# Moving a buffer fill and routing the second expert layer in three parts

**Profile.** How to read it: one execution, slowest core, us unless ns; L and a number is a source line. 1 busy time by engine, 2 the same in 40 slices (tenths; PEclk the granted TensorE clock), 3 DMA queues, 4 the chain that set the end, 5 groups by cost and what they waited for, 6 DMA issues and landing times.

```text
span 224.2 us, 3570 instructions
## 1 busy us (share of the span) xinstructions
PE 138.5 (62%) x1003; PEld 123.2 (55%) x1003; DVE 112.6 (50%) x564; ACT 73.6 (33%) x231; POOL 94.1 (42%) x115
## 2 busy tenths in 40 slices
PE   0001529999990698096999984000009999999920
PEld 0000219999990698043777763000009999999910
DVE  1898802535473053056699679981001464646520
ACT  2028005353430232015677547040003535353400
POOL 8040177777000000588862031477720245555650
PEclk9999999999997589659999998555555999999985
DMA  4999369497999941111110000025538898896000
GB/s 133 309 366 310 114 249 328 147 365 248 251 295 296 398 153 47 37 47 35 50 37 0 1 3 1 24 95 226 199 114 271 303 339 266 281 339 248 4 3 0
DMA packets 28131, 38.85 MB, mean 173 GB/s; under 512 B 3380, under 2 KB 21721, under 8 KB 28112
## 3 DMA queue, kind: packets, MB, share of 16 engines
q1 hardware_dynamic: 23248, 31.83, 42.4%
q0 software_dynamic: 2752, 5.74, 9.1%
q10 hardware_dynamic: 2112, 1.05, 1.6%
HBM read 12.06 MB, written 9.25 MB: 95 GB/s over the span
## 4 chain that ended last, share of the span: by engine, by line
PE 51%; DVE 14%; POOL 13%; DMA 10%; issue 6%; SPq 2%; ACT 1%; POOLq 1%; DVEq 0%
PE bank L562 20%; PE bank L573 18%; POOL yin L357 5%; POOL sorted L368 5%; DMA spare<-blocks 3%; PE bank L544 3%; DVE norm L707 2%; POOL rs L343 2%; DMA rows<-in_L_attn_x 2%; PE bank L619 2%; DMA xin<-y,source 2%; PE bank L610 2%; PE bank L533 1%; DMA sorted<-rows,pos 1%; DVE stats L701 1%
## 5 line engine op out<-in xcount | busy, mean ns | idle before, releaser
L377 POOL DMA_INDIRECT out<-ybuf,xin x23 | 22.6, 983 | 30.9 <-DVE ybuf L998 26.3
L435 ACT ACTIVATE xt<-bank 128x128 f32<-128x128 f32 x46 | 13.1, 285 | 63.3 <-PE bank L544 61.6
L357 POOL DMA_INDIRECT yin<-sorted,pos x16 | 16.5, 1029 | 39.1 <-DMA sorted<-ybuf 35.2
L350 POOL DMA_INDIRECT xin<-y,source x23 | 22.2, 966 | 20.4 <-DVE source L916 13.7
L544 PE MATMUL bank<-ident,xin 128*128 128x128 f32 x46 | 13.8, 303 | 25.9 <-DMA xin<-sorted 20.3
L982 DVE TENSOR_SCALAR hid<-bank,blocks 128x128 f32<-128x128 f32 x32 | 9.0, 344 | 33.4 <-PE bank L562 32.7
L343 POOL TENSOR_TENSOR rs<-var,minus_half 128x2 f32<-128x2 f32 (+3 forms) x12 | 12.4, 1034 | 24.9 <-DVE var L719 24.7
L544 PEld LDWEIGHTS bank<-ident,xin 128*128 128x128 f32 x46 | 7.1, 154 | 26.6 <-DMA xin<-sorted 20.6
L562 PE MATMUL bank<-xt,blocks 128*128 128x128 f32 x128 | 20.2, 310 | 0.0
L412 ACT ACTIVATE rows<-rows,shift,rstd 128x128 f32<-128x128 f32 x32 | 12.6, 479 | 21.3 <-DVE shift L742 21.3
L562 PE MATMUL bank<-xt,spare 128*128 128x128 f32 x96 | 14.5, 301 | 7.6 <-DMA spare<-blocks 7.6
(11 more groups left out here) (168 smaller groups left out, 295.5 us busy)
## 6 DMA issues: line engine op xcount, KB each, us to landing
stage<-blocks SPq DMA_DIRECT2D x18, 578.0 KB, 3.9
spare<-blocks SPq DMA_DIRECT2D x12, 578.0 KB, 4.3
sorted<-empty_row SPq DMA_DIRECT2D x1, 2990.0 KB, 17.4
xin<-sorted SPq DMA_DIRECT2D x23, 130.0 KB, 3.2
blocks<-in_L_ffn_W SPq DMA_DIRECT2D x4, 512.0 KB, 8.0
blocks<-in_L_ffn_W SPq DMA_DIRECT2D x8, 256.0 KB, 7.8
sorted<-ybuf SPq DMA_DIRECT2D x23, 64.0 KB, 5.0
rows<-in_L_attn_x SPq DMA_DIRECT2D x4, 256.0 KB, 3.7
```

The source lines that it names most:

```text
L350: G.indirect_dma_start(xin[:, t % XIN, 0:D], None, y_d, bass.IndirectOffsetOnAxis(ap=source[:, t:t + 1].bitcast(U32), axis=0)).then_inc(xi ...
L357: G.indirect_dma_start(yin[:, j, :], None, sorted_d[0], bass.IndirectOffsetOnAxis(ap=pos[:, j:j + 1].bitcast(U32), axis=0)).then_inc(y_in[ ...
L377: G.indirect_dma_start(out_d.rearrange("b s d -> (b s) d"), bass.IndirectOffsetOnAxis(ap=xin[:, t % XIN, ID:ID + 1].bitcast(U32), axis=0), ...
L435: A.activation(xt[:, t % 3], xt_ps[t % 2], ACT.Copy).then_inc(s["xt_copied"], 1)
```

**Old kernel.**

| | before |
|---|---|
| median of 3 runs | 224.9 us (224.32 to 227.1) |
| the profiled execution | 225.89 us, span 224.2 us |
| TensorE (PE) busy | 138.5 us, 62% of the span |
| VectorE (DVE) busy | 112.6 us, 50% |
| GpSimd (POOL) busy | 94.1 us, 42% |
| ScalarE (ACT) busy | 73.6 us, 33% |
| mean granted TensorE clock | 0.863 of full speed |
| the fill, `sorted<-empty_row` | 2990 KB, 17.4 us from issue to landing |

**Computes.**

```python
def ffn(x):                                   # B,S,D = 8,256,128; F,E = 512,8
    keys = jnp.einsum('btd,d->bt', x, wr) + br
    expert_idx = jnp.mod(jnp.floor(keys).astype(jnp.int32), E)
    for e in range(E):
        y = relu(x @ W1[e] + b1[e]) @ W2[e] + b2[e]
        out = jnp.where((expert_idx == e)[..., None], y, out)
    return out

def attn(x):                                  # 16 heads of 8, within each batch of 256 tokens
    q, k, v = elu(x @ Wq + bq) + 1, elu(x @ Wk + bk) + 1, x @ Wv + bv
    kv = jnp.einsum('bhsd,bhse->bhde', k, v)
    return (sigmoid(x @ Wg + bg) * merge(q @ kv)) @ Wo + bo

x = x + 0.5 * ffn(layernorm(x))
x = x + attn(layernorm(x))
x = x + 0.5 * ffn(layernorm(x))
```

**Change tried.**

- The fill of the second layer's buffer is issued after the last gather of `y` has landed, and no longer behind the store of tile 6 of the first layer.
- The first copies of weight blocks (and the attention's loads behind them) wait until three gathers of the first layer have landed.
- The second layer is routed in three parts, of 8, 6 and 2 tiles; the second and third part correct the slots by what came before them. The steps of the first part are placed in iterations 6 and 7 of the attention pipeline, several at a place (`SLOTS`); the second part's run behind the last batch's statistics, then the third part's.
- GpSimd issues two scatters of the first part, the root of part two, one scatter, the root of part three, and the rest.

```diff
-HT = 10
-PARTS = ((0, 0, TT), (1, 0, HT), (1, HT, TT))
+HT = 8
+PARTS = ((0, 0, TT), (1, 0, HT), (1, HT, TT - PER_BATCH), (1, TT - PER_BATCH, TT))
-FILL_AT = 6
+FIRST_GATHERS = 3
...
@@ SyncE
+            sp.wait_ge(xin_ready[0][FIRST_GATHERS - 1], 16)
             for x in range(EARLY):
                 weights(0, x)
             attention_loads()
             late = iter(range(EARLY, NX))
-
-            def fill():
-                sp.dma_start(sorted_d[1].rearrange("(p k) w -> p k w", p=P),
-                             empty_row[:].rearrange("p (a w) -> p a w", a=1).to_broadcast([P, NT, WIDE])).then_inc(filled, 16)
 
             for t in range(NT):
                 sp.wait_ge(L[0]["y_evac"], t + 1)
                 sp.dma_start(sorted_d[0][t * P:(t + 1) * P, :], ybuf[:, t % YB, :]).then_inc(stored[0][t % YB], 16)
                 for x in islice(late, 0 if t % 4 == 3 else 1):
                     weights(0, x)
-                if t == FILL_AT:
-                    fill()
-
-            sp.wait_ge(routed, 4)
+
+            sp.wait_ge(y_in[-1], 16 * NORM1[-1][1])
+            sp.dma_start(sorted_d[1].rearrange("(p k) w -> p k w", p=P),
+                         empty_row[:].rearrange("p (a w) -> p a w", a=1).to_broadcast([P, NT, WIDE])).then_inc(filled, 16)
+
+            sp.wait_ge(routed, len(PARTS) + 1)
...
@@ GpSimd
             root(FIRST2)
+            dispatch(1, 0, 2)
             root(FIRST2 + 1)
-            dispatch(1, 0, 1)
+            dispatch(1, 2, 3)
             root(FIRST2 + 2)
-            dispatch(1, 1)
+            dispatch(1, 3)
             dispatch(2)
+            dispatch(3)
...
@@ TensorE
-                if i == HALF_TURN + 2:
-                    rank_tokens(1)
                 if i < B:
                     project_kv(i)
                 if 0 <= i - 2 < B:
                     project_out(i - 2)
+                if i == HALF_TURN + 1:
+                    rank_tokens(1)
...
             rank_tokens(2)
+            rank_tokens(3)
             ffn(1)
...
@@ VectorE
+            def second_part_routing():
+
+                yield from inverse_root_levels(FIRST2 + 1)
+                dve.wait_ge(rstd_ready, FIRST2 + 2)
+                yield from route_experts(2)
+                yield from route_next(2)
+                yield from bases(2)
...
+            SLOTS = {HALF_TURN: (1, 1, 2, 3, 3), HALF_TURN + 1: (2, 0, 3, 4, 4), HALF_TURN + 2: (2, 3, 0, 0, 0),
+                     TURNS - 1: (0, 0, 0, 0, 0)}
...
+            def levels(k):
+                for _ in range(k):
+                    next(side, None)
...
-                if i < TURNS - 1:
-                    next(side, None)
+                slots = SLOTS.get(i, (1, 1, 1, 1, 1))
+                levels(slots[0])
...
                 if i == TURNS - 2:
 
+                    run(side)
+                    dve.wait_ge(x2_ready, B - 1)
+                    stats_of = signal(tile_stats(2, PER_BATCH * (d + 1), PER_BATCH))
+                    tile_dots(PER_BATCH * (d + 1), PER_BATCH)
                     dve.wait_ge(dve_step, stats_of)
-                    dve.wait_ge(x2_ready, B - 1)
-                    aggregate(2, PER_BATCH * d, PER_BATCH)
-                    stats_of = signal(tile_stats(2, PER_BATCH * (d + 1), PER_BATCH))
-                    next(side, None)
-                    dve.wait_ge(dve_step, stats_of)
-                    aggregate_of = signal(aggregate(2, PER_BATCH * (d + 1), PER_BATCH))
-                    next(side, None)
-                    dve.wait_ge(dve_step, aggregate_of)
+                    step(aggregate(2, PER_BATCH * d, 2 * PER_BATCH))
                     add_eps(2, HT, TT - PER_BATCH - HT)
-                    next(side, None)
+                    raw_key(2)
+                    side = second_part_routing()
...
             dve.wait_ge(x2_ready, B)
             step(tile_stats(2, TT - PER_BATCH, PER_BATCH))
             variance(2, TT - PER_BATCH, PER_BATCH)
-            tile_dots(TT - 2 * PER_BATCH, 2 * PER_BATCH)
-            second_bases()
-            raw_key(2)
-            inverse_root(FIRST2 + 1, pieces=2)
-            dve.wait_ge(rstd_ready, FIRST2 + 2)
-            run(route_experts(2))
-            route_second(2)
+            dots_of = signal(tile_dots(TT - PER_BATCH, PER_BATCH))
+            run(side)
+            dve.wait_ge(dve_step, dots_of)
+            raw_key(3)
+            inverse_root(FIRST2 + 2)
+            dve.wait_ge(rstd_ready, FIRST2 + 3)
+            run(route_experts(3))
+            run(route_next(3))
             ffn(1)
```

More of the change, by code:

```diff
@@ L117, in build @@
             sb(n, [P, E * TT]) for n in ("beyond", "newer0", "newer", "slot0", "slot1", "slot2", "slot3"))
[L119 to L124, removed]
+        PER_PART = range(len(PARTS))
+        cnt, extra_end, past = ([sb(f"{n}{p}", shape) for p in PER_PART]
+                                for n, shape in (("cnt", [P, E]), ("extra_end", [P, E]), ("past", [P, NX, E])))
+        extra = [sb(f"extra{p}", [P, E], I32) for p in PER_PART]
+        start, end0, newer_from, adj, adj_base, te_sum, te_before = (
+            [sb(f"{n}{p}", [P, w]) for p in PER_PART]
+            for n, w in (("start", E), ("end0", E), ("newer_from", E), ("adj", E), ("adj_base", E), ("te_sum", NX), ("te_before", NX)))
+        cnti, cnt_new, rank_base0, rank_base, first_new, added_end, start0 = (
+            sb(n, [P, E], I32 if n == "cnti" else FP32)
+            for n in ("cnti", "cnt_new", "rank_base0", "rank_base", "first_new", "added_end", "start_diff"))
+        te_new = sb("te_new", [P, NX])
+        older0, older = sb("older0", [P, E * TT]), sb("older", [P, E * TT])
         posf, pos, pos1 = sb("posf", [P, TT]), sb("pos", [P, TT], I32), sb("pos1", [P, TT], I32)
@@ L129, in build @@
         source = sb("source", [P, NT], I32)
-        past, tef, te0, tef2 = sb("past", [P, NX, E]), sb("tef", [P, NX]), sb("te0", [P, NX]), sb("tef2", [P, NX])
         te = sb("te", [P, 2, NX], I32)
@@ L505, in _ @@
                         rows_normal(1, b)
-            for b in range(HALF_BATCHES, B):
-                act.wait_ge(rstd_ready, FIRST2 + 2)
-                rows_normal(1, b)
+            for p, t0, t1 in ((p, t0, t1) for p, (f, t0, t1) in enumerate(PARTS) if p >= 2):
+                act.wait_ge(rstd_ready, FIRST2 + p)
+                for b in range(t0 // PER_BATCH, t1 // PER_BATCH):
+                    rows_normal(1, b)
             ffn(1)
@@ L799, in route_first @@
                 V.tensor_copy(tot[:, 0:n], r_ps[:, 1, 0:n])
-                k = signal(V.tensor_reduce(cnt[:], by_expert(r_ps[:, 1], p), AX.X, ALU.add))
+                k = signal(V.tensor_reduce(cnt[p][:], by_expert(r_ps[:, 1], p), AX.X, ALU.add))
                 yield
@@ L803, in route_first @@
                 V.tensor_tensor(pre[:, 0:n], scan[:, 0:n], tot[:, 0:n], ALU.subtract)
-                k = signal(V.tensor_scalar(cnti[:], cnt[:], float(P), -1.0, ALU.max, ALU.add))
+                k = signal(V.tensor_scalar(cnti[:], cnt[p][:], float(P), -1.0, ALU.max, ALU.add))
                 yield
@@ L809, in route_first @@
                                 ALU.subtract)
-                k = signal(V.tensor_scalar(extra[:], cnti[:], 7, None, ALU.logical_shift_right))
+                k = signal(V.tensor_scalar(extra[p][:], cnti[:], 7, None, ALU.logical_shift_right))
                 yield
@@ L813, in route_first @@
                 V.tensor_tensor(rank[:, 0:n], rank[:, 0:n], r_ps[:, 0, 0:n], ALU.add)
-                k = signal(V.tensor_tensor_scan(extra_end[:], ones32[:, 0:E], extra[:], 0.0, ALU.mult, ALU.add))
+                k = signal(V.tensor_tensor_scan(extra_end[p][:], ones32[:, 0:E], extra[p][:], 0.0, ALU.mult, ALU.add))
                 yield
@@ L817, in route_first @@
                 V.tensor_tensor(by_expert(slot0, p), by_expert(rank, p), first_slot[:, :, 0:m], ALU.add)
-                V.tensor_tensor(past[:], extra_no[:], extra_end[:].rearrange("p (a e) -> p a e", a=1).to_broadcast([P, NX, E]),
+                V.tensor_tensor(past[p][:], extra_no[:], extra_end[p][:].rearrange("p (a e) -> p a e", a=1).to_broadcast([P, NX, E]),
                                 ALU.is_ge)
-                k = signal(V.tensor_tensor(adj0[:], extra_end[:], extra[:], ALU.subtract))
+                k = signal(V.tensor_tensor(start[p][:], extra_end[p][:], extra[p][:], ALU.subtract))
                 yield
                 dve.wait_ge(dve_step, k)
-                k = signal(V.scalar_tensor_tensor(adj[:], adj0[:], float(P), extra_base[:], ALU.mult, ALU.add))
+                k = signal(V.scalar_tensor_tensor(adj[p][:], start[p][:], float(P), extra_base[:], ALU.mult, ALU.add))
                 yield
                 dve.wait_ge(dve_step, k)
-                k = signal(V.scalar_tensor_tensor(by_expert(beyond, p), by_expert(rank, p), float(P), spread(adj[:], p),
+                k = signal(V.scalar_tensor_tensor(by_expert(beyond, p), by_expert(rank, p), float(P), spread(adj[p][:], p),
```

(127 more changed lines are left out.)

**After the run.** Change in run time: -2.7%.

The changed kernel takes 218.27 us in the median of 4 runs (217.06 to 218.99), where the kernel before took 224.61 us beside it (223.4 to 227.1): a ratio of 0.973, with a 95% interval of 0.9662 to 0.9798. The profiled execution took 218.99 us, and its span is 217.2 us. Its mean granted TensorE clock is 0.883; the kernel before had 0.863 in its profiled execution, and up to 0.885 in others. Of all runs told here, 227.1 us (kernel before), 218.02 us (no wait for gathers) and 219.58 us (old routing) are slow ones, over 1.5% above the fastest of their kernel: the ratios leave them out, the medians count them, and without them these three medians are 224.3, 215.0 and 217.0 us.

A forecast was written before the change was run, and what follows sets the result against it. The prediction took TensorE to bound the first expert layer until SyncE's queue stands still. It summed 10.1 + 1.5 + 3.5 - 1 = 14 us off 224.9 us and forecast 210.5 us, range 205.5 to 216 us.

The forecast's parts named there:

- 10.1 us from the fill: First expert layer: moving the fill removes TensorE's 7.6 us wait for weights and about 2.5 us of matmuls at lower clock.
- 1.5 us from the gathers: Start of the first layer: holding the first weight copies until three gathers landed shortens the first gather's 3.72 us landing.
- 3.5 us from the routing: Scatters before the second layer: the first starts about 7 us earlier, of which 3.5 us was counted as kept.
- 1 us of new waiting: First layer: remaining weight blocks land one to four microseconds before their tiles, so at most a microsecond of new waiting.
- The price: Attention loop: the packed routing steps in iterations 6 and 7 hold it up for about a microsecond.
- The strongest way to no gain: Late weight copies keep TensorE standing some 7 us at the same tile; third routing pass eats the scatters' gain: about 222 us.

**Why the prediction was right about the fill and wrong about the sum.**

The main cause of the measured 6.3 us (224.6 to 218.3) is the place of the fill. In the trace before, SyncE issued the fill of 2990 KB at 55.69 us and then stood for 9.10 us in issuing one store of 64 KB. The next block of weights left at 66.99 us and landed 7.62 us later, while TensorE stood. With the fill alone moved, the kernel took 216.9 us (ratio 0.965); with all of the change except that, it took 228.4 us. The fill is worth 7.8 us by itself and 10.1 us beside the rest of the change. No other part of it is a clear gain in these runs, and one, the wait for three gathers, is a clear loss: without it the changed kernel took 215.4 us.

The wait for the block, and the clock that it left behind, in the trace before: the columns are each engine's busy time with its instructions, the granted clock as a share of full speed (PEclk), the DMA share and GB/s.

```profile
core 0: us, PE busy (x) PEld busy (x) DVE busy (x) ACT busy (x) POOL busy (x), PEclk, DMA share, GB/s
74.75:79.75 5.00, 5.00 (x23) 5.00 (x24) 0.29 (x1) 1.42 (x5) 0.00 (x0) 0.50 1.00 385
```

```profile
PE bank L562 <- DMA spare<-blocks: 7.6, 1, 7.6
```

The forecast was 210.5 us, as 10.1 us from the fill, 1.5 us from the gathers and 3.5 us from the routing, less 1 us of new waiting. These add up to 14.1 us, which off 224.9 us leaves 210.8 us and not 210.5. Added one after the other, the medians went from 224.7 to 216.9 us with the fill, to 215.4 us with the routing, and back to 218.3 us with the wait for gathers. In this order the gathers miss by 4.4 us (1.5 us expected, 2.9 us lost), the routing by 2.0 us, and the fill with its new waiting by 1.3 us. With the wait added before the routing, the medians are 224.7, 216.9, 217.5 and 218.3 us, so the split between these two depends on the order.

- **The fill: 10.1 us, right in its mechanism and for the first layer.** With the fill alone moved, the first layer was 10.2 us shorter, and TensorE waited for no weights in it. The whole kernel gained less, 9.5 us of span between the two traces and 7.8 us by the medians. In the trace with the fill moved, attention was 1.2 us longer, in the dip of the clock that is told last; and the trace before is of one of the longer executions (225.9 us). The 10.2 us include the loss at the lower clock: the wait of 7.65 us was followed by 5 us at a granted clock of 0.50, which is 1.2 of 2.4 GHz, and there eight matmuls took up to 2.05 us and not 0.89. The Trainium skill says in "TensorE: Matmul & The Clock Gate", section "HAM oscillation", that a long wait for a transfer drops the engine's clock and the matmuls behind it start at half rate; the trace agrees, with 2.05 us against 0.89 us.
- **The new waiting: "at most a microsecond" was mis-sized.** The forecast had the remaining blocks land one to four microseconds ahead of their tiles. In the changed kernel two of them landed late, and TensorE stood 1.1 and 0.5 us for them and 0.6 us for VectorE. None of that came with the fill moved alone: the wait for gathers brought it.
- **The gathers: "I count 1.5 us" failed, in sign.** The forecast looked at the first gather alone. It did land earlier (2.63 us, from 3.72), but while TensorE still ran at about half its later pace: eight matmuls took 1.71 us, and not 0.89, though the granted clock reads 1.00 there. Only half a microsecond of the gain was left at the first matmuls of the expert's second product (37.20 us, from 37.67). Against that, the wait moved everything behind it in the same queue by 5.0 us: four weight copies, ten loads for the attention, then the stores and the other copies. So blocks came late. Without the wait the changed kernel's first layer was 2.4 us shorter and the kernel took 215.4 us, inside the range that was forecast (205.5 to 216 us). Adding the wait made the first layer 2.0 us longer in the kernel with the old routing (where the medians, 216.9 and 217.5 us, do not tell the two apart), and 3.5 us where the fill was in its old place (with the new routing beside it, which leaves the first layer's length as it is: 52.17 us against 52.22).
- **The routing: "I count 3.5 us" was mis-sized.** The mechanism was seen, but by the stages of the traces it is worth about 0.8 us. The forecast started from the first scatter, 7 us earlier. That came (from 3.4 us behind the last result of attention to 4.0 us ahead of it), but it is not what counts: thirteen of the sixteen scatters are issued behind the last batch's root and then run 1.27 us apart. What counts is the way from the last result of attention to the last scatter, and it fell from 23.25 to 18.86 us, by 4.4 us: 1.8 us as the last root comes sooner (2.6 us behind that result, from 4.5), and 2.5 us as two scatters fewer stand behind it. The price was set at about a microsecond and was 2.7 us: with the routing in three parts the attention takes 50.97 us against 48.26 us, in two traces without the dip of the clock told last. VectorE carries the first part's steps there: its busy time in this stage rose from 34.5 to 37.6 us. A further 0.9 us went into the landing of the last scatter, 3.49 us against 2.58. The third pass gives the block numbers late, so two copies of weights go out 0.7 us before that scatter; with these two issued later it landed in 2.50 us. The Trainium skill says in "DMA: Bandwidth & Descriptors", section "Issuing engines are not separate DMA queues", that transfers of SyncE and GpSimd run on the same 16 engines and interleave; the 0.99 us agrees with that.
- **Packing the steps into iterations 6 and 7 is not what costs the 2.7 us.** Spread one to a place, with the rest in one go in iteration 8, the steps held the attention for as long (52.75 us against 52.15, with the dip of the clock in both traces), and the kernel took 216.7 us against 215.4. That the cost is VectorE's own time for the steps fits this and its longer busy time; a third placement was not tried.
- **The strongest way to no gain did not come.** It supposed that late copies would keep TensorE standing some 7 us and that the third pass would eat the gain of the earlier scatters, for about 222 us. Both came in part: the late copies cost 2.4 us of the first layer, and the routing kept 0.8 of its 4.4 us.

The ledger from before to after, in microseconds of the two traces: first layer -7.9, attention +4.1, scatters -4.4, last scatter to first matmul +1.0, the rest +0.2, in all -7.0 of the span. Of the +4.1, 2.7 go with the routing steps on VectorE; the other 1.4 go with a dip of the clock, told last. Whether the change makes that dip likelier is open: it is in four traces, all of kernels with the fill moved, and two others with the fill moved are without it.

The routing's net of 0.8 us is read from traces. By the medians the kernel is 1.5 us faster with it where there is no wait for gathers, and 0.7 us slower where there is one, so whether it gains anything stays open at this size.

**What to carry to other kernels.**

A large transfer that nobody waits for can still set the pace: what stands behind it in the same queue is issued late, and the consumer of that is where the time is lost. So put it where the queue has nothing urgent behind it, and ask the same of every wait that is added to a queue: it delays all that follows, not only the transfer it is meant for. When work is moved earlier, count from the event that really ends last (here the last batch's root, with thirteen scatters behind it) and charge the engine that now does the work inside another loop.

**What the runs showed that was not expected.**

**A store that stands in issue, and a releaser that cannot be meant.** In the trace before, the store of 64 KB behind the fill is one row of SyncE's queue, and the list of its waits puts 9.2 us of it down to VectorE:

```profile
56.34 9.10 SPq L272 DMA_DIRECT2D sorted<-ybuf  x1
```

```profile
SPq L272 <- DVE ybuf L992: 9.4, 2, 9.2
```

But VectorE wrote results to `ybuf` at 53.76, 55.81, 57.56 and 59.60 us, about one every 1.9 us, so a wait of 9 us for the next one is not possible. The store stood behind the fill: the stand is gone when the fill is moved, and is back (8.53 us for two stores) when the fill is put back. What held the store there is not shown. The fill itself took 17.4 us beside weight copies and 13.0 us behind the gathers.

**A dip of the granted clock in one execution and not in another.** Early in the attention the profiled execution of the changed kernel ran some microseconds at the lower clock. So did those with the fill moved alone, without the wait for gathers, and with the steps spread out; the kernel with the two weight copies moved later, whose program differs only behind the routing of the second layer, did not. The first row names the columns; then come 5 us of the changed kernel, of the one without the wait for gathers, and of the one with the two copies later:

```profile
core 0: us, PE busy (x) PEld busy (x) DVE busy (x) ACT busy (x) POOL busy (x), PEclk, DMA share, GB/s
97.00:102.00 5.00, 4.13 (x14) 3.09 (x15) 3.59 (x22) 1.84 (x6) 4.17 (x4) 0.66 0.13 33
```

```profile
94.00:99.00 5.00, 4.41 (x15) 3.03 (x15) 3.68 (x22) 2.03 (x6) 4.26 (x5) 0.66 0.17 43
```

```profile
94.00:99.00 5.00, 4.17 (x20) 2.87 (x21) 3.81 (x24) 2.87 (x8) 4.18 (x5) 1.00 0.12 30
```

The dip goes with 1.2 us of attention (52.15 against 50.96 us in the last two). The matmuls are spaced with short waits there, and what decides between the two levels was not tried. A difference of about a microsecond between two single traces of this kernel should be looked at in this stage first.
